# Two-layer graph transformer: the expert layers' entry moved ahead of the block border

## The edit

The buffers of the first weights' parts, the split features and the PSUM banks become shared by all blocks. Attention and convolution, before their border, transpose the first three normalized tiles together (turn_early) and the last two one by one (turn_late), split them, split the three first weights, and compute three of the four quarters of the first expert's first product; the expert block starts with the fourth. In attention the last aggregation writes to its own bank and no longer waits for the division of the aggregation before it; eight spare calls at attention's end go, and in convolution five of eight stay. The rows for the expert biases of the second layer are loaded and transposed inside convolution. GpSimd's additions that rebuilt the whole features become ScalarE copies from PSUM. In the first expert block the gate products move ahead of the second product. The diff, cut (late_columns picks one tile's columns; split_late_low, whole_late and first_weight_low are the late or VectorE forms of what is shown):

```diff
+def first_weights_high(act, nc, g, entry, whole):
+    for m in range(3):
+        nc.scalar.copy(g.w_parts[0][:, m], whole[m][:]).then_inc(entry.w_hi, 1)
+def turn_early(pe, nc, g, entry):
+    pe.wait_ge(entry.xn, EARLY)
+    for k in range(KB):
+        for t in range(EARLY):
+            mm = nc.tensor.transpose(g.fm[k][:, 1, t * R:(t + 1) * R], g.xn[:, t, k * P:(k + 1) * P], g.ident[0:R, 0:R])
+    mm.then_inc(entry.turned, 1)
...
+def turn_late(pe, nc, g, entry, t):
+    pe.wait_ge(entry.xn, t + 1)
+    for k in range(KB):
+        mm = nc.tensor.transpose(g.rt[t - EARLY][:, k * R:(k + 1) * R], g.xn[:, t, k * P:(k + 1) * P], g.ident[0:R, 0:R])
+    mm.then_inc(entry.turned, 1)
...
+def split_early_high(act, nc, g, entry):
+    act.wait_ge(entry.turned, 1)
+    for k in range(KB):
+        ins = nc.scalar.copy(g.xT_parts[0][:, k, 0:EARLY * R], g.fm[k][:, 1, 0:EARLY * R])
+    ins.then_inc(entry.high, 1)
+def split_late_high(act, nc, g, entry, t):
+    act.wait_ge(entry.turned, t - EARLY + 2)
+    to, src = late_columns(g, g.xT_parts[0], t)
+    nc.scalar.copy(to, src).then_inc(entry.high, 1)
...
+def whole_early(act, nc, g, entry):
+    act.wait_ge(entry.low, 1)
+    for k in range(KB):
+        ins = nc.scalar.copy(g.xT[:, k, 0:EARLY * R], g.fm[k][:, 1, 0:EARLY * R])
+    ins.then_inc(entry.whole, 1)
...
+def split_early_low(dve, nc, g, entry):
+    dve.wait_ge(entry.high, 1)
+    for k in range(KB):
+        at = (slice(None), k, slice(0, EARLY * R))
+        ins = nc.vector.tensor_tensor(g.xT_parts[1][at], g.fm[k][:, 1, 0:EARLY * R], g.xT_parts[0][at].bitcast(F32), ALU.subtract)
+    ins.then_inc(entry.low, 1)
...
+def first_product(pe, nc, g, entry, half, f):
+    at = slice(half * CH, (half + 1) * CH)
+    tiles = 1 if half == 0 else T - EARLY + 1
+    if half:
+        pe.wait_ge(entry.low, 1)
+        if entry.needs_whole:
+            pe.wait_ge(entry.whole, 1)
+    pe.wait_ge(entry.high, tiles)
+    pe.wait_ge(entry.w_hi, 1)
+    mm = product(pe, nc, [(g.fm[f][:, half, 0:CH], at)], KB, lambda i, k: g.w_parts[i][:, 0, k, f * P:(f + 1) * P], lambda j, k: g.xT_parts[j][:, k],
+                 left_low=(entry.w_lo, 1), right_low=(entry.low, tiles))
+    if half:
+        mm.then_inc(entry.fm_done, 1)
...
-        cnt = [a.ps(f"cnt{t}", [P, BANK]) for t in range(T)]
-        aux = [a.ps(f"aux{i}", [P, BANK]) for i in range(3)]
+        cnt = [g.fm[0][:, 0], g.fm[0][:, 1], g.fm[1][:, 0], g.fm[1][:, 1], g.rt[0][:]]
+        aux = [g.rt[1][:], g.rt[2][:], g.aux[:]]
...
-                sums = aux[0][0:R, 0:AGG_END].rearrange("p (h o) -> p h o", h=GH)
+                sums = (aux[0] if t < T - 1 else aux[2])[0:R, 0:AGG_END].rearrange("p (h o) -> p h o", h=GH)
...
             weigh(T - 1)
+            for t in range(1, EARLY):
+                standard(t)
             finish(T - 2)
-            for t in range(1, T - 1):
-                standard(t)
-            finish(T - 1)
-            standard(T - 1)
+            split_early_low(dve, nc, g, entry)
+            standard(T - 2)
+            first_weight_low(dve, nc, g, entry, g.first_w[0])
             dve.wait_ge(edges_mm, T)
             nc.vector.tensor_reduce(g.deg[:], aux[1][0:R, DEG:DEG + T * T].rearrange("p (t s) -> p s t", t=T), AX.X, ALU.add)
+            finish(T - 1)
+            split_late_low(dve, nc, g, entry, T - 2)
+            standard(T - 1)
+            split_late_low(dve, nc, g, entry, T - 1)
...
+            act.wait_ge(g.first_w_in, 48)
+            first_weights_high(act, nc, g, entry, g.first_w)
+            split_early_high(act, nc, g, entry)
+            whole_early(act, nc, g, entry)
+            for t in range(EARLY, T):
+                split_late_high(act, nc, g, entry, t)
+            for t in range(EARLY, T):
+                whole_late(act, nc, g, entry, t)
...
-                if t:
+                if t == T - 1:
+                    pe.wait_ge(edges_turned, T)
+                elif t:
                     pe.wait_ge(agg_made, t)
                 pe.wait_ge(tails, t + 1)
+                to = aux[0] if t < T - 1 else aux[2]
...
+            pe.wait_ge(used, GH * T)
+            turn_early(pe, nc, g, entry)
             aggregate(T - 1)
-            pe.wait_ge(edges_turned, T)
-            spare_matmuls(nc, g, aux[2])
+            turn_late(pe, nc, g, entry, T - 2)
+            pe.wait_ge(zeros, 6)
+            for f in range(KB):
+                first_product(pe, nc, g, entry, 0, f)
+            pe.wait_ge(agg_made, T - 1)
+            turn_late(pe, nc, g, entry, T - 1)
+            first_product(pe, nc, g, entry, 1, 0)
...
         @block.gpsimd
         def _(pool_eng):
             own = Own(pool_eng, pool)
-            for part in range(2):
-                nc.gpsimd.memset(xT_parts[part][:, :, N:NF].bitcast(F32), 0.0).then_inc(pads, 1)
-            pool_eng.wait_ge(pads, 2)
-            for m in range(3):
-                pool_eng.wait_ge(w_hi, m + 1)
+            for m in range(1, 3):
                 rest(nc.gpsimd, w[0][m], raw[0][m]).then_inc(w_lo, 1)
-            for k in range(KB):
-                pool_eng.wait_ge(xt_lo, k + 1)
-                nc.gpsimd.tensor_tensor(g.xT[:, k], xT_parts[0][:, k].bitcast(F32), xT_parts[1][:, k].bitcast(F32), ALU.add).then_inc(xt_ready, 1)
...
-            act.wait_ge(w_in[0], 48 + BEFORE[0])
-            for m in range(3):
-                nc.scalar.copy(w[0][m][0][:], raw[0][m][:]).then_inc(w_hi, 1)
-            for k in range(KB):
-                act.wait_ge(xt_mm, k + 1)
-                nc.scalar.copy(xT_parts[0][:, k, 0:4 * R], rt[1 + k][:, 0:4 * R])
-                nc.scalar.copy(xT_parts[0][:, k, 4 * R:N], (rt[0], aux)[k][:, 0:R]).then_inc(xt_hi, 1)
-            if top2:
-                act.wait_ge(par_mm, 1)
-                nc.scalar.copy(par_col[:].rearrange("p m e -> p (m e)"), fm[1][:, 1, 0:2 * KB * E]).then_inc(par_ready, 1)
-                act.wait_ge(par_ready, 1)
...
-            for k in range(KB):
-                for t in range(T):
-                    to = rt[1 + k][:, t * R:(t + 1) * R] if t < 4 else (rt[0], aux)[k][:, 0:R]
-                    mm = nc.tensor.transpose(to, g.xn[:, t, k * P:(k + 1) * P], g.ident[0:R, 0:R])
-                mm.then_inc(xt_mm, 1)
-            if top2:
-                pe.wait_ge(par_in, 32)
-                for m in range(2):
-                    for k in range(KB):
-                        at = (m * KB + k) * E
-                        mm = nc.tensor.transpose(fm[1][:, 1, at:at + E], par[:, m, k * P:(k + 1) * P], g.ident[0:E, 0:E])
-                mm.then_inc(par_mm, 1)
-            def hidden(e, m, s, first=False):
-                src, src_lo = (xT_parts, xt_lo) if m == 0 else (hid_parts[0], hid_lo)
+            def hidden(e, m, s):
...
-            pe.wait_ge(pads, 2)
-            hidden(0, 0, 0, first=True)
+            first_product(pe, nc, g, entry, 1, 1)
+            def logits():
+                for t in range(T):
+                    for k in range(KB):
+                        mm = nc.tensor.matmul(aux[0:R, t * E:(t + 1) * E], g.xT[:, k, t * R:(t + 1) * R], gate_w[:, k], start=k == 0, stop=k == KB - 1)
+                mm.then_inc(logit_mm, 1)
             pe.wait_ge(gate_in, GATE_IN)
-            pe.wait_ge(xt_ready, KB)
-            if top2:
-                pe.wait_ge(par_ready, 1)
+            if not top2:
+                logits()
...
-                    tile_standardize(nc, own, g, g.x1, g.xn, t - 1, tile_rstd)
-            tile_standardize(nc, own, g, g.x1, g.xn, T - 1, tile_rstd)
+                    tile_standardize(nc, own, g, g.x1, g.xn, t - 1, tile_rstd, entry.xn)
+            split_early_low(dve, nc, g, entry)
+            tile_standardize(nc, own, g, g.x1, g.xn, T - 1, tile_rstd, entry.xn)
+            for t in range(EARLY, T):
+                split_late_low(dve, nc, g, entry, t)
...
+            act.wait_ge(g.first_w_in, FIRST_W_IN)
+            first_weights_high(act, nc, g, entry, g.first_w)
+            split_early_high(act, nc, g, entry)
+            act.wait_ge(row_lo, 2 * T + HB)
+            whole_early(act, nc, g, entry)
+            for t in range(EARLY, T):
+                split_late_high(act, nc, g, entry, t)
+            for t in range(EARLY, T):
+                whole_late(act, nc, g, entry, t)
...
-            spare_matmuls(nc, g, aux)
+            spare_matmuls(nc, g, aux, 5)
+            for u in (H3 + HB - 2, H3 + HB - 1):
+                pe.wait_ge(fm_free[u % 2], u // 2 + 1)
+            turn_early(pe, nc, g, entry)
+            first_product(pe, nc, g, entry, 0, 0)
+            turn_late(pe, nc, g, entry, T - 2)
+            first_product(pe, nc, g, entry, 0, 1)
+            turn_late(pe, nc, g, entry, T - 1)
+            first_product(pe, nc, g, entry, 1, 0)
```

More of the change, by code:

```diff
@@ L46 @@
 LEAK = 0.2
-SPARE, SPARE_END = 4, 8
+SPARE = 4
+EARLY = 3
 FAR = 1e30
@@ L109, in rest, with first_weight_low @@
     return engine.tensor_tensor(lo[at], whole[at], hi[at].bitcast(F32), ALU.subtract)
```

(53 more changed lines are left out.)

68 lines of the change are left out of this document (34 added, 34 removed).

## The program it belongs to

```python
x = x + gnn0(xn) + mix0(xn)             # graph attention, linear attention
x = x + ffn0(layernorm(x))              # 8 experts: W1, batch norm, relu, W2, batch norm, relu, Wo; gated sum
xn = layernorm(x)
x = x + gnn1(xn) + mix1(xn)             # three graph convolutions, kernel attention
x = x + ffn1(layernorm(x))              # 6 experts of three products, router, best two
```

## The kernel as it stood

| what | value |
|---|---|
| median of three runs | 729.99 us (727.29 to 730.35) |
| profiled execution | 733.21 us, span 731.5 us |
| TensorE matmul busy | 680.5 us (93%) |
| VectorE busy | 471.3 us (64%) |
| ScalarE busy | 375.1 us (51%) |
| GpSimd busy | 239.6 us (33%) |
| mean granted TensorE clock | 0.956 of full |

### Its profile

The page is one execution under the profiler, slowest core; times in us unless marked ns, Lnnn a source line. Parts: engine busy times, 40 slices in busy tenths (PEclk is TensorE's granted clock), DMA queues, the critical chain, the costliest instruction groups (busy, mean ns, idle before and its releaser), DMA issues. The chain is left out here.

```text
span 731.5 us, 13045 instructions
## 1 busy us (share of the span) xinstructions
PE 680.5 (93%) x4789; PEld 657.2 (90%) x4789; DVE 471.3 (64%) x971; ACT 375.1 (51%) x633; POOL 239.6 (33%) x220
## 2 busy tenths in 40 slices
PE   5999999799899999789999999999789999979995
PEld 5999999699899999789999999999789788978994
DVE  7999998998275565646456456556725533647663
ACT  6977776862255654356546546546313231335451
POOL 1031030011443330584364364364423021164420
PEclk9999999898599999799999999999989999989999
DMA  4000001000352200121021021010034200032101
GB/s 131 18 1 1 2 1 70 0 2 1 96 152 72 72 0 1 42 71 37 29 65 36 29 65 36 29 36 0 1 101 127 88 1 1 1 95 75 57 0 36
DMA packets 31975, 30.66 MB, mean 42 GB/s; under 512 B 5021, under 2 KB 29780, under 8 KB 31935
## 3 DMA queue, kind: packets, MB, share of 16 engines
q1 hardware_dynamic: 31935, 30.13, 14.0%
HBM read 29.47 MB, written 0.65 MB: 41 GB/s over the span
## 5 line engine op out<-in xcount | busy, mean ns | idle before, releaser
L645 PE MATMUL count_cnt<-count_src_space,count_dst_space 125*125 125x313 bf16 x800 | 112.3, 302 | 8.2 <-DVE count_src_space L363 6.4
L645 PEld LDWEIGHTS count_cnt<-count_src_space,count_dst_space 125*125 125x125 bf16 x800 | 109.0, 139 | 10.5 <-DVE count_src_space L363 7.1
L109 DVE TENSOR_TENSOR ffn_hid_lo<-ffn_hid,ffn_hid_hi 128x628 fp32r<-128x628 f32 x56 | 52.1, 934 | 63.3 <-ACT ffn_hid L1109 63.2
L360 DVE TENSOR_SCALAR count_dst_space<-count_node_no,count_dst_f 125x626 bf16<-125x626 f16 x160 | 54.6, 385 | 0.1
L109 POOL TENSOR_TENSOR heads_w_lo<-first_head_raw,heads_w_hi 128x512 fp32r<-128x512 f32 x32 | 45.7, 1441 | 15.2 <-ACT heads_w_hi L1478 15.1
L109 POOL TENSOR_TENSOR heads_kT_lo<-heads_kT,heads_kT_hi 128x628 fp32r<-128x628 f32 x16 | 24.7, 1542 | 67.7 <-ACT heads_kT L1499 67.7
L1109 ACT ACTIVATE ffn_hid_hi<-ffn_fm,g_affine 128x628 fp32r<-128x628 f32 x32 | 28.0, 875 | 33.3 <-PE ffn_fm L1177 31.7
L109 POOL TENSOR_TENSOR ffn_w_lo<-ffn_raw,ffn_w_hi 128x512 fp32r<-128x512 f32 x21 | 28.6, 1372 | 40.9 <-DVE ffn_w_hi L971 40.9
L542 ACT ACTIVATE count_src_space<-count_away,count_field,count_neg_field 125x314 bf16<-125x314 f16 x75 | 42.0, 638 | 0.0
L172 POOL TENSOR_SCALAR g_rstd<-g_mv 125x1 f32<-125x1 f32 x15 | 4.4, 290 | 113.8 <-DVE g_mv L165 113.7
L109 POOL TENSOR_TENSOR ffn_w_lo<-first_w,ffn_w_hi 128x512 fp32r<-128x512 f32 x21 | 27.8, 1331 | 37.3 <-DVE ffn_w_hi L971 36.0
(11 more groups left out here) (400 smaller groups left out, 1938.8 us busy)
## 6 DMA issues: line engine op xcount, KB each, us to landing
first_w<-in_L_ffn_expert_w SPq DMA_DIRECT2D x9, 256.0 KB, 4.4
ffn_raw<-in_L_ffn_expert_w SPq DMA_DIRECT2D x9, 256.0 KB, 2.8
first_w<-in_L_ffn_W SPq DMA_DIRECT2D x8, 256.0 KB, 4.7
ffn_raw<-in_L_ffn_W SPq DMA_DIRECT2D x8, 256.0 KB, 2.8
first_head_raw<-in_L_mix_Wk SPq DMA_DIRECT2D x8, 256.0 KB
first_head_raw<-in_L_mix_Wq SPq DMA_DIRECT2D x8, 256.0 KB
first_head_raw<-in_L_mix_Wv SPq DMA_DIRECT2D x8, 256.0 KB
first_head_raw<-in_L_mix_Wo SPq DMA_DIRECT2D x8, 256.0 KB, 3.3
```

The source lines that it names most:

```text
L109: return engine.tensor_tensor(lo[at], whole[at], hi[at].bitcast(F32), ALU.subtract)
L360: ins = nc.vector.tensor_scalar(hot_dst[:, i, :], node_no[:], dst_f[:, c:c + 1], None, ALU.is_equal)
L645: mm = nc.tensor.matmul(cnt[t][0:R, 0:LO], hot_dst[:, i, t * R:(t + 1) * R], hot_src[:, i, 0:LO], start=first, stop=last)
```

## Expected

The prediction took a chain through all engines to set the time at both borders. Gains of 4.4, 3.7 and 3 us (last aggregation) less 1 us of added work gave 10.1 us, so 720 us, range 714 to 725.5 us.

## On the chip

New time over old: 1.0206, so slower.

The kernel after takes 743.75 us (median of four, 743.26 to 744.69); the kernel before, run beside it, 728.85 us (727.29 to 730.35). The ratio is 1.0206, with an interval of 1.0178 to 1.0235: about 2% slower. The profiled execution took 744.69 us with a span of 742.9 us, against 733.21 and 731.5 us before. The profiled execution of the kernel before was slower than its four timed runs, so the two profiles lie 11.5 us apart where the medians lie 14.9 us apart.

What follows compares the result with a forecast made beforehand.

Steps and rivals of the forecast that it cites:

- the last term of the sum: Against the gains: about 1 us for added transposes and weight loads still issued only behind the border, nearer their use.
- The last aggregation: Before the first border: own bank and early transposes remove TensorE's wait; 4.2 us shorter if the clock stays up, 3 counted.
- The chain at the first border: Last normalization's end to first hidden activation: 7.9 us falls to an estimated 3.5 us, a gain of 4.4 us.
- The same chain at the second border: Normalization to activation there: 6.9 us falls to 2.5 us; with about 0.7 us delay, a gain of 3.7 us.
- The delay of the normalization by VectorE's early split: At the second border, VectorE's early split delays the last normalization by about 0.7 us.
- The step from "the first activation comes sooner" to "the end comes sooner": At both borders: the shorter chains' gains, 4.4 and 3.7 us, were counted in full in the kernel's time.
- The strongest other way that the prediction named: Both entries: clock stays at half after short waits, second expert's weights hold up products; no gain, about 729 us.

Runs made afterwards that it cites:

- the fastest version: Kernel after the change with bias-row, router and gate loads issued early, border waits filled with spare products, gate products back behind the second product: 720.66 us.

## Afterwards

### Why the prediction was wrong

The prediction was 720 us; the kernel took 743.75. The main cause is one that the prediction did not price at all. The change moves the second layer's expert bias rows, two loads of 6 KB, from the expert block to convolution, where they are issued behind the layer's weights and six broadcast vectors, and puts four small transposes of them into TensorE's list ahead of convolution's products. TensorE waited 11.69 us there. With that part alone put into the kernel before, it took 741.96 us instead of 729.89; with only these loads issued earlier the changed kernel took 731.18 us, and with the loads left late but the transposes moved behind later products 729.01 us. So it is the user's place in TensorE's list, together with the load's place in the queue.

The step that failed is therefore the last term of the sum, "about 1 us of added transposes and of weight loads": it looked at the loads behind the borders only, and passed over a load and a wait that the change adds inside convolution. By the two profiles convolution's start alone lost 12.2 us, and between the first activation and the second product 5.8 and 4.2 us more went to waits for loads, half clock and, in the first layer, gate products that now stand in front. The table seems to give 4.5 us of this back between the first expert's second product and convolution, but most of that belongs to this one profile of the kernel before: the stretch took 337.7 us in it, 333.2 us after, and 334.7 and 333.9 us in the kernel before with only the last aggregation's own bank or only the bias rows' part put in, which leave the instructions of this stretch as they were.

A second part of the change is not in the sum at all, the gate products' move ahead of the second product. With the bias rows loaded first and the router's and gate's loads issued a block earlier the changed kernel took 728.93 us, and with the gate products also put back behind the second product 722.7 us. So this move cost about 6 us by the medians. With TensorE's waits at the borders filled by spare products, putting the gate products back gave 2.6 us (723.28 to 720.66 us), which is within the noise.

The other steps, one by one:

- The last aggregation, to gain 3 of 4.2 us: right, and on the careful side. It fell from 8.66 to 4.48 us with the clock at 1.00. The own bank alone, put into the kernel before, gave 725.64 us against 729.68, 4.0 us. The runs also showed that the early transposes suffice: with the bank shared again, in the fastest version, it still took 4.58 us.
- The chain at the first border, from the last normalization to the first activation, 7.9 to 3.5 us: right (3.41 us).
- The same chain at the second border, 6.9 to 2.5 us, less 0.7 us of delay: wrong in its path. Only the last tile's work was to lie behind the normalization, but TensorE's list still had an earlier quarter product's end, the transposes of the tile before and another quarter product in front, most of it at half clock, and came to the last tile's transposes 2.36 us after the normalization (654.04 against 651.68). The chain took 5.06 us. The delay of the normalization by VectorE's early split was sized right: 0.78 us, from 650.49, when its input was ready, to 651.27. The stretch up to the normalization got 2.5 us longer in all; I put about 1.5 us of it down to the half clock that followed TensorE's long wait in convolution (0.50 from 552.0 to 555.6 us).
- The step from "the first activation comes sooner" to "the end comes sooner": not true as it stood. In the first layer TensorE next waited 1.40 us for the last gate load and ran the gate products in front, 4.37 us at half clock, so that 8.9 us of lead were 3.0 us at the second product. In the second layer it waited 3.51 us for router loads issued only behind the border, and the second product came 9.5 us later than before.

The strongest other way that the prediction named, a clock at half through both entries for about 729 us, gives the time of the changed kernel with all these loads issued early, 728.93 us, but its mechanism only in part: the granted clock was at 0.50 from the first border to 202 us, but at the second border it had a mean of 0.80 and was back at 1.00 for the router products, and TensorE waited there for no load. With spare products in TensorE's waits at both borders the clock behind the first went to 1.00 and 0.99 around a stretch at 0.71, at the second to 1.00, and the time to 723.28 us; with the gate products also put back, to 720.66 us (ratio to the kernel before 0.9887, 0.9847 to 0.9928). Some 9 of the 10 us that were forecast can be had, then, but not by the change as it was made.

The Trainium skill, page "TensorE: Matmul & The Clock Gate", section "A second HAM failure mode: psum-queue depth-cycling", says of one measured kernel that frequent small idle times between groups of matmuls sent the clock back and forth between its levels. This case's traces agree: waits of 0.19 to 0.94 us go with a mean of 0.78 at the second border, and with the waits filled it was 1.00. The page "DMA: Bandwidth & Descriptors" of the Trainium skill, section "Queues, rings and completion order", says that each DMA engine takes the descriptors of a ring in order. That fits what is seen: 12 KB issued behind the large loads landed 8.3 us later, and issued right behind the first weight load they held up nothing.

### What to carry to other kernels

When work moves ahead of a border, list every load that it reads, with the time at which that load is issued and what stands ahead of it in its queue; a wait in an engine's list stops all that stands behind it, however small its own work is. Price the gain at the next point where everything meets (here the second product), not at the first instruction that comes sooner. Where a chain is cut into small pieces, look at the granted clock in the pieces, and fill their waits or move optional products behind the chain.

### What the runs showed of the hardware that I had not expected

- Two loads of 6 KB took 8.3 us from issue to landing in a queue behind a load of 1 MB and six broadcast vectors of 125 KB, and each of these vectors kept SyncE's queue for 1.0 to 2.7 us.
- Busy time alone did not raise the clock at once: in the changed kernel with all its loads issued early TensorE was busy for all of 190.7 to 202.0 us behind the first border and stayed at 0.50, where the stretch before it (1.14 of 2.50 us busy) was at 0.53; with spare products ahead of that stretch, which kept it at 1.00, the two that followed were at 0.71 and 0.99.
- The same wait need not have the same end: in the last layer a wait of 0.73 us (to 729.02 us) was followed by a clock of 0.50 (730 to 733 us) in the profile after, while in the profile before one of 0.74 us at the same place (to 719.60 us) left it at 1.00 (718 to 722 us). Three microseconds at half clock hold the work of 1.5 us, so differences of that size between two single profiles need no cause in the kernel.
